# Moving one weight-scale request from SyncE's queue to GpSimd's, and reordering TensorE's last Wo products

## The edit

SyncE no longer asks for the scales of tile 57. GpSimd asks for them on its own DMA queue, after it has joined tile 56 and before it starts tile 57. In the tail, TensorE turns heads 5 and 6 before the last attention product instead of among the Wo products; the turn of head 7 and the first half of the Fourier fold come ahead of the last Wo product, and VectorE copies heads 5 and 6 before its two q+k sums. The fold's two semaphore steps are given together by its second half.

```diff
@@ SyncE @@
             for slot in range(WB + 6, SLOTS):
                 load_slot(slot)
-                if slot == WB + 12:
-                    scales_of(NB + 1)
@@ GpSimd, join(n) @@
-                wait_apart(pool, scale_in, 32 * (n + 1), pool_passed)
+                if n <= NB:
+                    wait_apart(pool, scale_in, 32 * (n + 1), pool_passed)
+                else:
+                    wait_apart(pool, step("last_scale_in"), 32, pool_passed)
@@ GpSimd, the tail @@
             last_line(NB)
             narrow(NB + 1)
             join(NB)
+            wait_apart(pool, scaled, NB + 1, pool_passed)
+            for b in range(2):
+                pool.dma_start(scale[b * QBLK:(b + 1) * QBLK, :],
+                               scales[NB + 1, b].partition_broadcast(QBLK)).then_inc(step("last_scale_in"), 16)
             first_lines(NB + 1)
             last_line(NB + 1)
             join(NB + 1)
@@ TensorE @@
-            def project_out(h):
+            def project_out(h, half=None):
                 pe.wait_ge(attn_t, h + 1)
-                for g in range(0, G, 2):
+                for g in range(0, G, 2) if half is None else (2 * half,):
...
-            prev_values(NCH, 0)
-            turn_attention(5)
-            project_out(5)
-            turn_attention(6)
-            turn_output(NB - 1)
-            project_out(6)
-            turn_attention(7)
-            project_out(7)
-            used[0] += 3 * KT // 2
-
             def fold(n):
-                slot = next_slot()
+                slot = FOUR[n]
+                pe.wait_ge(w_in[slot % WB], 32 * (slot // WB + 1))
...
-                m.then_inc(w_used, 1)
-
+                return m
+
+            turn_attention(5)
+            turn_attention(6)
+            prev_values(NCH, 0)
+            project_out(5, 0)
+            turn_output(NB - 1)
+            project_out(5, 1)
+            project_out(6)
+            turn_attention(7)
             pe.wait_ge(summed, 1)
             fold(0)
+            project_out(7)
             pe.wait_ge(step("two_idents"), 1)
             mean_and_turn(0, xa)
-            fold(1)
+            fold(1).then_inc(w_used, len(FOUR))
+            used[0] = FOUR[-1] + 1
@@ VectorE @@
+            attention_t(5)
+            attention_t(6)
             sum_q_k(0)
-            attention_t(5)
             sum_q_k(1)
-            attention_t(6)
             add_output(NB - 1, NKV - 1)
```

## The program it belongs to

```python
# cross attention: 32 query heads, 8 key/value heads of width 128
q = (LN(x) @ Wq + bq);  k, v = split(ctx @ Wkv + bkv)
x = x + softmax(q k^T / sqrt(128)) v @ Wo + bo
# quantised part, every weight = NF4[code] * scale (one scale per 64 inputs), plus rank-16 terms
y = LN(x); a = (Wq'y + Wk'y + Wv'y) / 3; y1 = y + Wo'a
x = x + y1 + Wdown(silu(Wgate y1) * (Wup y1))
# last layer: base product plus an inverse real FFT of a rank-40 term (here a product with a 512x512 matrix)
z = LN(x); x = x + W_base z + b_base + 0.5 * irfft(sum_e (coefs_e * mask_e) (enc z))
```

## Where the time went without the edit

| what | value |
|---|---|
| time, median of 3 runs | 1045.17 us (1044.91 to 1045.31) |
| the profiled execution's own time | 1043.96 us |
| span of its trace | 1042.2 us |
| TensorE busy | 1016.8 us (98% of the span) |
| VectorE busy | 758.4 us (73%) |
| ScalarE busy | 590.3 us (57%) |
| GpSimd busy | 474.3 us (46%) |
| TensorE's mean granted clock | 0.999 |

### One profiled run, no edit

How to read it: one execution, slowest core, us unless ns; L and a number is a source line. 1 busy time by engine, 2 the same in 40 slices (tenths; PEclk the granted TensorE clock), 3 DMA queues, 4 the chain that set the end, 5 groups by cost and what they waited for, 6 DMA issues and landing times.

```text
span 1042.2 us, 19683 instructions
## 1 busy us (share of the span) xinstructions
PE 1016.8 (98%) x7083; PEld 933.9 (90%) x7083; DVE 758.4 (73%) x1676; ACT 590.3 (57%) x1249; POOL 474.3 (46%) x637
## 2 busy tenths in 40 slices
PE   7999999999999999999999999999999999999997
PEld 5878989999999999999999999999999999999643
DVE  5777777767877687777876777777877678766665
ACT  5465566556656566555665566565665556655430
POOL 2344544455534545455544455445454444544330
PEclk9999999999999999999999999999999999999999
DMA  9731211122212222122221222112222115353966
GB/s 311 245 126 59 64 55 55 59 65 59 69 41 69 76 63 69 41 69 67 71 57 54 65 60 69 59 56 68 66 63 65 57 42 168 118 152 117 304 201 221
DMA packets 73537, 98.91 MB, mean 95 GB/s; under 512 B 8688, under 2 KB 42496, under 8 KB 73440
## 3 DMA queue, kind: packets, MB, share of 16 engines
q1 hardware_dynamic: 72448, 96.12, 30.1%
q10 hardware_dynamic: 896, 1.51, 0.4%
q0 software_dynamic: 96, 0.02, 0.0%
HBM read 82.81 MB, written 14.81 MB: 94 GB/s over the span
## 4 chain that ended last, share of the span: by engine, by line
PE 86%; DMA 5%; DVE 4%; ACT 2%; POOL 2%; SPq 1%; issue 1%; POOLq 0%; DVEq 0%
PE p_kv L73 18%; PE p_kv L74 18%; PE p_kv L75 18%; PE p_t L670 7%; PE p_o L73 4%; PE p_o L74 4%; PE p_o L75 4%; PE p_s L73 2%; PE p_s L74 2%; PE p_s L75 2%; PE p_s L753 2%; DMA wkv_raw<-in_wkv 1%; PE p_o L680 1%; PE p_ot L658 1%; DMA expanded_weights<-slots 1%; DMA ctx_st<-in_ctx_t 1%
## 5 line engine op out<-in xcount | busy, mean ns | idle before, releaser
L523 POOL TENSOR_SCALAR slots<-code 128x512 f32<-128x512 bf16 x232 | 154.1, 664 | 224.0 <-DVE slots L1296 153.3
L1292 DVE TENSOR_TENSOR slots<-slots 128x512 f32<-128x512 f32 x232 | 176.3, 760 | 3.3 <-POOL slots L523 1.5
L543 POOL TENSOR_TENSOR slots<-slots 128x512 f32<-128x512 f32 x58 | 75.7, 1304 | 202.5 <-DVE slots L1292 202.5
L1101 ACT ACTIVATE slots<-code,drop_and_offsets 128x512 f32<-128x512 bf16 x232 | 148.4, 714 | 29.8 <-POOL slots L543 29.1
L1245 DVE TENSOR_TENSOR v_lo<-p_kv,v_hi 128x256 fp32r<-128x256 f32 x196 | 83.2, 425 | 107.7 <-ACT v_hi L1066 106.6
L1066 ACT ACTIVATE v_hi<-p_kv 128x256 fp32r<-128x256 f32 x196 | 75.1, 384 | 137.8 <-PE p_kv L75 137.2
L1257 DVE TENSOR_TENSOR pt_lo<-p_t,pt_hi 128x512 fp32r<-128x512 f32 x224 | 133.4, 617 | 23.3 <-ACT pt_hi L1077 23.3
L1247 DVE SCALAR_TENSOR_TENSOR k_lo<-p_kv,bk_sb,k_hi 128x448 fp32r<-128x448 f32 x112 | 76.3, 682 | 100.3 <-ACT k_hi L1066 99.6
L1066 ACT ACTIVATE k_hi<-p_kv,bk_sb 128x448 fp32r<-128x448 f32 x112 | 70.9, 634 | 130.7 <-PE p_kv L75 129.8
L1077 ACT ACTIVATE pt_hi<-p_t 128x512 fp32r<-128x512 f32 x224 | 115.0, 542 | 41.6 <-PE p_t L670 41.5
L73 PE MATMUL p_kv<-wkv_hi,ctx_even_hi 128*128 128x256 f32 x448 | 126.4, 282 | 1.0 <-DVE v_lo L1245 0.9
(11 more groups left out here) (238 smaller groups left out, 2694.2 us busy)
## 6 DMA issues: line engine op xcount, KB each, us to landing
code<-in_codes SPq DMA_DIRECT2D x58, 256.0 KB, 2.7
scale<-in_scales SPq DMA_DIRECT2D x116, 128.0 KB, 3.1
expanded_weights<-slots SPq DMA_DIRECT2D x56, 256.0 KB, 2.1
ctx_st<-in_ctx_t SPq DMA_DIRECT2D x96, 112.0 KB, 2.0
ring_hi<-expanded_weights SPq DMA_DIRECT2D x22, 256.0 KB, 5.4
ring_lo<-expanded_weights SPq DMA_DIRECT2D x22, 256.0 KB, 5.3
wq_hi<-in_wq SPq DMA_DIRECT2D x4, 1024.0 KB, 6.5
wq_lo<-in_wq SPq DMA_DIRECT2D x4, 1024.0 KB, 6.5
```

Of the source, the lines that this page charges most:

```text
L523: nc.gpsimd.tensor_scalar(slots[:, slot, :], code16[:], LINES[j][0], LINES[j][1], ALU.mult, ALU.add).then_inc(pool_lines, 1)
L1101: nc.scalar.activation(slots[:, slot, :], code16[:], ACT.Identity, bias=offsets[:, k:k + 1], scale=LINES[j][0]).then_inc(act_lines, 1)
L1292: nc.vector.tensor_tensor(slots[:, slot, :], slots[:, slot, :], slots[:, other, :], ALU.max).then_inc(merged, 1)
```

## On the chip

The edit hardly moved the run time (-0.47%).

| | before | with the change |
|---|---|---|
| first measurement, median | 1045.51 us (6 runs, 1044.91 to 1046.37) | 1041.08 us (6 runs, 1037.53 to 1042.83) |
| second measurement, median | 1042.96 us (35 runs, 1040.01 to 1046.00) | 1039.94 us (12 runs, 1038.56 to 1042.06) |
| span of the trace | 1042.2 us | 1041.0 us |

The ratio was 0.9953 (95% interval 0.9936 to 0.9970) in the first measurement and 0.9977 (0.9965 to 0.9988) in the second: the change makes the kernel faster, by 4.4 us in the first medians and 3.0 us in the second. (The ratios are not quite the quotients of the medians, 0.9958 and 0.9971.)

A forecast was written before the change was run, and what follows sets the result against it. Late weight transfers were taken to bound the tail before, VectorE's chain after. Saving 3.5 + 1.2 (new order) - 1.4 (requests) = 3.3 us, taken as 3.1, gave 1042.1 us, range 1040.5 to 1043.8.

The forecast's parts named there:

- That the weights set the end before, and VectorE would set it after: Tail: waits end in a weight transfer, 1.64 us before the last down product; with slots about 12 us earlier, VectorE limits.
- the stretch before the rank products: End of the streamed down products: rank products start at about 1028.3 instead of 1031.84 us, 3.5 us saved.
- The sum: Whole tail: 3.5 + 1.2 - 1.4 = 3.3 us saved, taken as 3.1.
- the waits for weights in the gate products before: TensorE's gate products before the change: smaller waits on weight transfers, some 2 us, which would go.
- What the requests cost GpSimd: GpSimd ahead of tile 57's lines: its two DMA requests delay the lines by 1.1 to 1.5 us.
- What the new order gives: TensorE up to the first layer norm: fewer gaps and half the fold off the path, 1.0 to 1.4 us earlier.
- small new waits: Allowance on the whole saving, lowering it from 3.3 to 3.1 us.
- The way to end slower: GpSimd: each request holds it 2.5 us, lines 3.8 us late net, time about 1045.6 us or a little above.

## Review

### Why the prediction was right, and where it was off

**The main cause.** SyncE serves its requests in order, and the one for the scales of tile 57, the last expanded weight tile, stood in front of eleven ring slots of streamed weights while it waited for GpSimd: SyncE was silent for 11.8 us. Call the tail what runs from the first head's Wo product to the end of the kernel. With that request alone moved to GpSimd, the tail shrank from 73.33 to 71.20 us and the time from 1042.96 to 1040.86 us; with the reordering alone the tail shrank to 72.26 us and the time did not measurably change (1042.89 us). With both, the tail took 69.85 and 69.92 us in two traces. The 3.4 to 3.5 us are about two thirds request and one third order.

**That the weights set the end before, and VectorE would set it after.** Right in the main. Before, the last streamed down product waited 1.64 us for its weights; after, no gate or down product waits for a transfer. The forecast had the stretch before the rank products (the first work behind the streamed down products) 3.5 us shorter, by a sum that started from VectorE's last gating product (1025.74 us before) and added a turn and two down slots. The stretch from GpSimd's first line of tile 57 to these products shrank by 3.96 us. The sum put the rank products about 2.6 us behind VectorE's last gating product, and they came 2.33 us behind it (1028.39 to 1030.72). VectorE's own chain was also 0.2 us shorter, 17.46 us from the first line instead of 17.65. That the chain which these lines start sets the end was tested by a kernel that cut GpSimd's two requests into four: the lines came 1.0 us later and the tail grew by 1.0 us, to 70.93 us, with nothing absorbed. One detail is finer than forecast: the last wait for VectorE is at the third of four pieces (its gating product ends at 1026.22, the turn starts at 1026.28), and from there TensorE works without a gap; the last piece was ready at 1028.39, only 0.16 us before TensorE came to it. So TensorE is close behind, and by these rows a faster last gating product alone would gain nothing.

**A misreading that cost nothing.** The forecast put the waits for weights in the gate products before at some 2 us. They were about 1.4 us: from the second group of these products to the first turn behind them it took 10.63 us before and 9.19 us after. The sum did not use the figure.

**What the requests cost GpSimd.** Mis-sized. The forecast took 1.1 to 1.5 us from a request at the kernel's start (one took 0.54 us); it was 1.62 us. The two requests themselves took 1.14 us, as forecast. What the sum left out is the wait ahead of them: GpSimd sat idle for 0.59 us before its first request, where it had started its lines 0.20 us after the join.

**What the new order gives.** 1.06 us in the first trace and 1.05 us in the second, against a forecast of 1.0 to 1.4 us; it passed undiminished down the chain from the layer norm to the gate products, as the kernel with the reordering alone showed (1.07 us of tail).

**The sum.** 3.5 + 1.2 - 1.4 = 3.3 us were forecast, lowered to 3.1 for small new waits; the tail gave -3.96 + 1.62 - 1.06 - 0.08 = -3.48 us. The miss on the requests and the larger gain in the weights offset each other in part. The time fell by 4.4 us in the first measurement and by 3.0 us in the second, and 3.48 us (a ratio of 0.9967) lies inside both intervals. What differs between the times and the tail has to lie ahead of the tail, in the 56 blocks and the start of the kernel, whose code is the same: in eight traces of six kernels the tail's start lay anywhere from 966.88 to 971.15 us. In two traces of the changed kernel alone it lay 4.3 us apart while the tails agreed within 0.1 us. Of these 4.3 us, 2.2 are there by 96 us: the same ScalarE row (`alpha<-drop_and_offsets`) starts at 97.96 us in the first trace and at 95.75 in the second, and the granted clock from 12 to 14 us was 0.50 in the first and 1.00 in the second. So the time that the first measurement saved beyond the tail is most simply scatter ahead of it, though six runs do not prove it.

**The way to end slower.** The forecast's strongest one had each request hold GpSimd for 2.5 us. One took 0.57 us.

**What stayed open.** Placing the requests behind the lines should bring the 1.6 us back. It brought the lines forward by 1.6 us, but in both traces of that kernel (tails 69.84 and 69.82 us) TensorE's clock was at half for a while over the first gate products, of which the first 16 took 5.2 us instead of 3.6, and TensorE's own products then set the end at nearly the same place. Its median times, 1040.23 and 1041.22 us, show no gain over the change's 1039.94 us either (ratios 0.9974 and 0.9970 against 0.9977, with overlapping intervals). Its five runs whose mean clock was 1.000 had a median of 1037.86 us, against 1039.13 us for the five such runs of the change; that, and an estimate of 68.3 us for the tail with the 1.6 us of the half clock taken off TensorE's 26.86 us from y (the normed input of the gate products) to the rank products, point to the gain being there when the clock holds. Neither shows it.

### What to carry to other kernels

A queue that serves in order should not hold a request whose wait belongs to another engine's late work, unless nothing urgent stands behind it; look for gaps in the issuing engine's own rows, not in the waits of those who receive. When the request moves to the engine that releases it, count its cost on that engine as wait plus issue, and ask whose chain starts behind it. When an effect is smaller than the scatter of the untouched part, measure the touched stretch from a fixed event at its head: here two traces of one kernel with spans 4.2 us apart agreed within 0.1 us in the tail.

### What the runs showed of the hardware

TensorE's granted clock fell from 2.4 to 1.2 GHz at the first gate products in four of eight traces. What TensorE did just before does not tell them apart: in the 7 us ahead of the first gate product it had been busy for 5.30 or 5.31 us in all eight. These are windows (busy time of each engine, then granted clock, DMA share, GB/s) of the kernel with the requests behind the lines, where it fell, and of the second trace of the change, where it did not:

```profile
995.80:1002.80 7.00, 5.30 (x52) 2.94 (x49) 4.28 (x10) 0.76 (x2) 1.06 (x2) 1.00 1.09 348
1002.80:1006.30 3.50, 3.50 (x15) 1.59 (x14) 1.71 (x4) 1.83 (x3) 2.53 (x2) 0.55 1.09 348
```

```profile
994.40:1001.40 7.00, 5.31 (x52) 2.91 (x49) 4.28 (x10) 0.78 (x2) 1.08 (x2) 1.00 1.09 348
1001.40:1004.90 3.50, 3.50 (x21) 1.41 (x19) 1.75 (x4) 1.79 (x3) 2.55 (x2) 1.00 1.10 349
```

All four falls came in kernels with the slots early, but the two traces of the change have the slots early and no fall, so no cause is named here. A fall cost TensorE 1.6 us (5.19 instead of 3.58 us for 16 matmuls). What that costs the kernel depends on how long TensorE waits for VectorE's chain otherwise. In the change TensorE has 1.54 us of waits for VectorE left (0.59 + 0.95 us). With the request alone moved, and a fall, these waits were used up, and the rank products still came 19.79 us after GpSimd's first line, as without a fall. With four requests one wait of 0.95 us was left. With the requests behind the lines, which start VectorE's chain 1.6 us earlier, the fall reached the end.
